# Rows of the spline tables of a graph network padded from 130 to 131 floats

## The edit

A row of the spline tables, `ZW`, is 131 floats instead of 130, the last one unused. As 131 has no factor up to 16 but 1, a DMA of one row is no longer cut into 13 pieces of 10 floats. Four slots of 8 rows of 131 floats don't fit into `ring` (4,160 floats per partition), so the fourth slot of the spline layers moves behind the two side buffers in `accS`. The copy that fills the table in SBUF and the memset of the ones take the new row width.

```diff
--- before.py
+++ after.py
@@ -43,7 +43,7 @@
 LN_EPS = 1e-5
 SB = BLOCKS + 1
 TABLES = 4
-ZW = 2 * (D + 1)
+ZW = 2 * (D + 1) + 1
 USED = GB * AC
 HCH = SCH // 2
 SIDE = 2
@@ -312,7 +312,10 @@
 
             w = WIDTH[kind]
 
-            home, j = (ring, j) if j < 8 else (linN, j - 8) if j < 14 else (hN, j - 14)
+            if kind == "spline" and j == 3:
+                home, j = accS, 2
+            else:
+                home, j = (ring, j) if j < 8 else (linN, j - 8) if j < 14 else (hN, j - 14)
             v = home[:, j * CH * w:(j + 1) * CH * w].rearrange("p (s w) -> p s w", w=w)
             return v[:, steps, :]
 
@@ -701,7 +704,8 @@
 
                 q = n_o.next() - 1
                 a.wait_ge(p_o, q + 1)
-                st = big[:, g * (GB * ZW):(g + 1) * (GB * ZW)].rearrange("p (b k w) -> p b k w", k=2, w=D + 1)
+                st = big[:, g * (GB * ZW):(g + 1) * (GB * ZW)].rearrange(
+                    "p (b w) -> p b w", w=ZW)[:, :, 0:2 * (D + 1)].rearrange("p b (k w) -> p b k w", w=D + 1)
                 for lo, hi in ((0, 4), (4, GB)):
                     o = acc[:, 2 + 2 * (q % 2) + lo // 4, 0:(hi - lo) * 2 * D]
                     ins = A.copy(st[:, lo:hi, :, 0:D], o.rearrange("p (b k w) -> p b k w", k=2, w=D))
@@ -1373,7 +1377,7 @@
 
             def dot_layer():
 
-                ones_z = big[:, 0:BLOCKS * ZW].rearrange("p (b w) -> p b w", w=D + 1)[:, :, D:D + 1]
+                ones_z = big[:, 0:BLOCKS * ZW].rearrange("p (b w) -> p b w", w=ZW)[:, :, D:2 * (D + 1):D + 1]
                 link(V.memset(ones_z, 1.0))
                 shares(4)
                 for g in range(GROUPS):
```

## The program it belongs to

```python
def spline_conv(x, src, dst, u, W, lw, b):          # two of them, K = 2
    k = W.shape[0]
    v = u[:, 0] * (k - 1)
    i0 = jnp.clip(jnp.floor(v), 0, k - 1).astype(jnp.int32)
    frac = v - i0.astype(v.dtype)
    i1 = jnp.minimum(i0 + 1, k - 1)
    Z = jnp.einsum('ni,kio->nko', x, W)
    msg = (1.0 - frac)[:, None] * Z[src, i0] + frac[:, None] * Z[src, i1]
    agg = jax.ops.segment_sum(msg, dst, num_segments=x.shape[0])
    cnt = jax.ops.segment_sum(jnp.ones_like(dst, dtype=x.dtype), dst, num_segments=x.shape[0])
    out = agg / jnp.maximum(cnt, 1.0)[:, None]
    return out + x @ lw + b
...
edge_index = jnp.stack([src, dst])                   # 200,000 edges, dst sorted; x is 6250 x 64
x = _layernorm(x + _L0_gnn_ref(x, edge_attr_64, ..., src, dst), axis=-1)
x = _layernorm(x + _L1_gnn_ref(x, src, dst, L1_gnn_W1, L1_gnn_W2), axis=-1)
x = _layernorm(x + _L2_gnn_ref(x, edge_index, edge_weight1, ...), axis=-1)   # spline_conv, relu, twice
x = _layernorm(x + _L3_gnn_ref(x, edge_index, node_vec, L3_gnn_W), axis=-1)
```

## Where the time went without the edit

| | |
|---|---|
| time, median of 3 | 15,422.61 us (15,411.63 to 15,429.17) |
| profiled execution | 15,418.16 us, span 15,416.3 us |
| busy: PE, PEld, DVE, ACT, POOL | 57%, 54%, 40%, 7%, 66% |
| granted TensorE clock, mean | 0.513 |
| DMA q0 (GpSimd's queue) | 490,464 packets, 426.68 MB, 19.1% of 16 engines |
| DMA q10 | 110,624 packets, 2.36 MB, 0.4% of 16 engines |
| chain that ended last | POOL 37%, ACTq 32%, issue 17%, DMA 7%, PE 4%, DVE 2% |

### Its profile

How to read it: one execution, slowest core, us unless ns; L and a number is a source line. 1 busy time by engine, 2 the same in 40 slices (tenths; PEclk the granted TensorE clock), 3 DMA queues, 4 the chain that set the end, 5 groups by cost and what they waited for, 6 DMA issues and landing times.

```text
span 15416.3 us, 197557 instructions
## 1 busy us (share of the span) xinstructions
PE 8753.4 (57%) x40810; PEld 8320.0 (54%) x40811; DVE 6133.3 (40%) x11803; ACT 1101.0 (7%) x2838; POOL 10116.1 (66%) x9679
## 2 busy tenths in 40 slices
PE   3666565777757777767427714770674144444443
PEld 3556565767747767666426614660664144444443
DVE  3444454555545555543213302330332143333334
ACT  1222220000000000000000000000000000000000
POOL 5777757777757777567517723771675078888887
PEclk5555555555555555555555555555555555555555
DMA  4433422222222222222102201220221044454444
GB/s 84 87 76 77 87 54 51 55 52 49 58 42 48 59 49 55 44 56 55 38 14 55 55 16 34 55 55 10 44 55 38 13 67 71 71 72 71 71 71 73
DMA packets 1111765, 842.49 MB, mean 55 GB/s; under 512 B 727603, under 2 KB 852097, under 8 KB 1110779
## 3 DMA queue, kind: packets, MB, share of 16 engines
q0 software_dynamic: 490464, 426.68, 19.1%
q1 hardware_dynamic: 510203, 409.34, 10.2%
q10 hardware_dynamic: 110624, 2.36, 0.4%
HBM read 761.71 MB, written 75.49 MB: 54 GB/s over the span
## 4 chain that ended last, share of the span: by engine, by line
POOL 37%; ACTq 32%; issue 17%; DMA 7%; PE 4%; DVE 2%; POOLq 0%; ACT 0%; DVEq 0%; SPq 0%
ACTq L784 27%; POOL ring L597 14%; POOL linN L597 11%; POOL sums L642 9%; DMA sums<-ring,idxb 7%; ACTq L357 6%; POOL hN L597 3%; PE acc L963 2%; PE acc L1038 0%; PE acc L973 0%; PE acc L977 0%; PE acc L923 0%; POOL big L583 0%; DMA efs<-eft_dram 0%; PE acc L905 0%
## 5 line engine op out<-in xcount | busy, mean ns | idle before, releaser
L607 POOL DMA_INDIRECT ring<-tabS,idxb x3168 | 2989.0, 944 | 2843.0 <-issue 1824.9
L1450 DVE TENSOR_TENSOR hot<-sm,relC 128x1024 f32<-128x1024 f32 x1010 | 1236.3, 1224 | 5000.3 <-PE acc L977 3808.2
L597 POOL DMA_INDIRECT ring<-tab,idxb x2496 | 2367.2, 948 | 1087.6 <-issue 759.8
L642 POOL DMA_INDIRECT sums<-ring,idxb x1616 | 2495.9, 1544 | 570.0 <-issue 451.3
L963 PE MATMUL acc<-msg,hot 128*128 128x68 f32 (+1 forms) x9696 | 2006.3, 407 | 125.8 <-DVE msg L1580 113.3
L963 PEld LDWEIGHTS acc<-msg,hot 128*128 128x128 f32 x9696 | 1984.9, 319 | 171.6 <-issue 171.4
L973 PE MATMUL acc<-ring,hot 128*128 128x65 f32 x6336 | 1452.4, 421 | 1092.9 <-DMA ring<-tabS,idxb 1084.6
L597 POOL DMA_INDIRECT linN<-tab,idxb x1776 | 1675.8, 944 | 541.4 <-issue 541.4
L973 PEld LDWEIGHTS acc<-ring,hot 128*128 128x128 f32 x6336 | 1382.0, 330 | 1161.5 <-issue 1161.5
L1038 PE MATMUL acc<-dstN,hot 128*128 x6464 | 1439.7, 423 | 421.8 <-DVE hot L1444 416.6
L1038 PEld LDWEIGHTS acc<-dstN,hot 128*128 128x128 f32 x6464 | 1398.8, 331 | 475.0 <-issue 470.5
(11 more groups left out here) (274 smaller groups left out, 6441.5 us busy)
## 6 DMA issues: line engine op xcount, KB each, us to landing
relrow<-rel_d SPq DMA_DIRECT2D x808, 256.0 KB
ring<-keyR_d SPq DMA_DIRECT2D x202, 512.0 KB, 4.9
accS<-tabS SPq DMA_DIRECT2D x4096, 0.5 KB
accS<-tabS ACTq DMA_DIRECT2D x4096, 0.5 KB
efs<-eft_dram SPq DMA_DIRECT2D x202, 256.0 KB
ring<-tabS,idxb POOLq DMA_INDIRECT x3168
ring<-tab,idxb POOLq DMA_INDIRECT x2496, 2.4
linN<-tab,idxb POOLq DMA_INDIRECT x1776
```

The source lines that it names most:

```text
L597: pool.indirect_dma_start(slot(kind, j)[:, r, :], None, table, bass.IndirectOffsetOnAxis(ap=idxb[:, j, r:r + 1], axis=0)).then_inc(g_row[j ...
L607: pool.indirect_dma_start(slot(kind, j % use)[:, r, :], None, table, bass.IndirectOffsetOnAxis(ap=idxb[:, j, r:r + 1], axis=0)).then_inc(g ...
L642: pool.indirect_dma_start(sums_d[t], bass.IndirectOffsetOnAxis(ap=idxb[:, j, r:r + 1], axis=0), sums_out[:, j, r * D:(r + 1) * D], None, c ...
L1450: V.tensor_tensor(hot[:, j % 2, :].rearrange("p (s n) -> p s n", n=P), iotaS.unsqueeze(1).to_broadcast([P, CH, P]), relC[:, ds(k0, CH)].un ...
```

## Expected

GpSimd's gathers were to bound the spline layers: 3,928 us against 5,653 us, 1,725 us less, with 60 us given back, taking 15,422.61 us to 13,760 us, range 13,690 to 14,600.

## Timing with the edit

The edit saved 11.0% of the run time.

The changed kernel takes 13,726.92 us (median of 3 runs, 13,721.89 to 13,732.52), against 15,422.61 us before: a ratio of 0.8901, 95% interval 0.8881 to 0.8922, or 1,696 us less.

A forecast was written before the change was run, and what follows sets the result against it.

The forecast's parts named there:

- TensorE's whole idle time for side rows: Spline layers: TensorE's 1,708.5 us idle for side rows, 427 us at each of four places, was the time to win.
- The price of a one-piece issue: SyncE's and ScalarE's queues: a single-row DMA issue with one descriptor falls from 0.78 us to 0.25 to 0.35 us.
- The length of a side chunk: Side queues: at 0.3 us per issue a chunk falls from 1,385 to about 893 us, index loads and register steps unchanged.
- The threshold: Side queues: to free a leg of its 427 us wait, the issue must fall by 0.42 us, to 0.37 us.
- The middle case: Side queues: the issue falls only to 0.6 us, saving four times 190 us, and the time is 14,660 us.
- What bounds the layers afterwards: Spline layers: GpSimd's gathers at 1.24 us each set the pace, 3,928 us against 5,653 us between side issues before.
- 60 us given back: Spline layers: 60 us of the saving lost to starts and gathers that no longer run ahead during a wait.
- The way it might have been slower: Gathers: whole rows on one DMA engine delay each by 0.05 us, issue stays 0.78 us, 15,580 us; slower 0.03.

## Review

### Why the prediction was right, and what it mis-sized

The prediction was 13,760 us in a range of 13,690 to 14,600; the change took the kernel from 15,422.61 to 13,726.92 us. Some words used below: most chunks of 1,024 edges are gathered by GpSimd; a side chunk is one whose table rows SyncE's or ScalarE's queue fetches one by one; a leg is the stretch of 96 gathered chunks after which TensorE takes up two side chunks; a piece is one of the equal parts into which a DMA cuts its row.

**The main cause.** In each spline layer the queues of SyncE and ScalarE fetched side chunks by 1,024 DMAs of one table row. An issue took 785 to 787 ns while the 130-float row went as 13 pieces, a side chunk 1,385 us, its leg of main chunks about 952 us, and TensorE sat idle for the difference four times, 1,708.5 us in all. With 131 floats a row is one piece and the issue 223 to 234 ns; that idle time is zero. It is shown from both sides: with the padding kept but 130 of the 131 floats moved the kernel took 15,405.8 us (0.9995 of before, interval 0.9985 to 1.0004), and the unpadded kernel with 127 floats moved, one piece, took 13,732.75 us (0.8908 of before). The row pitch and the fourth gather slot, which the change moved to another tile, had no effect that can be measured.

**That TensorE's whole idle time for side rows would go, and that this was the gain: right.** GpSimd's idle time before its spline gathers fell by 1,693.3 us, the time by 1,696 us. The Trainium skill, in "DMA: Bandwidth & Descriptors", section "Why a DMA increments its semaphore by 16 and not by 1", says that software can split a contiguous row by its largest factor up to 16. The trace agrees: 13 pieces for 130 floats and 1 for 131 (26 and 2 packets per row on ScalarE's queue), and in two more runs the packets are those of 2 pieces for 122 floats, 4 for 124, 7 for 119 and 16 for 128, and of 7 for 7 and 1 for 61, 31 and 17.

**The price of a one-piece issue: just below the estimate, and near by luck of the rows chosen.** I estimated 0.25 to 0.35 us from other cheap issues (252 ns, 333 ns) and it was 0.223 and 0.234 us on the two queues. That those issues move far more was no argument: with rows fetched in part, one piece of 68 to 244 bytes took 223 ns as one of 524 did, while two pieces took 607 ns.

**The length of a side chunk: mis-sized.** I forecast 893 us, holding the loads of the node indices (one per four rows) and the small steps fixed; it was 667 us. Two terms shrank besides the median issue: on ScalarE's queue the index load from 757 to 507 ns, and the first issue behind a load from 1.27 us to 0.455 us, each worth about 0.06 us per row. Per row the time fell by 1.352 - 0.652 = 0.70 us, of which the issue's 0.564 us is only four fifths. This had no effect on the kernel's time, since anything under the 952 us of a leg is hidden.

**The threshold: too strict.** I said that the issue must fall to 0.37 us to free a leg. With 128 floats moved, in 16 pieces, the issue took 0.552 us and the leg already had no wait, because the row took 0.884 us and the chunk 905 us; a leg is free once the row takes under 952 / 1,024 = 0.93 us. The step that failed is the same one, a saving counted on the issue alone: there the index load took 310 ns for 757 and no issue over 777 ns, so that the row fell by 0.468 us, of which the median issue's 0.235 us is half. The middle case that I had priced, an issue of 0.6 us that saves 190 us in each leg, held for two pieces, where the index load stayed at 761 ns: with 607 ns the first leg waited 240.8 us, 180 us less than the 421.2 us of the same leg before.

**What bounds the layers afterwards: right, and the error of 33 us lies mostly in the stretch before.** The forecast was GpSimd's gathers at 0.94 + 0.30 us, 3,928 us for 3,168 of them, and 60 us given back, 3,988 us. From the first to the last gather the two layers now take 10,599.4 - 6,595.8 = 4,004 us, 16 us more. But for the kernel before I took the stretch between the side issues, 5,653 us, while its gathers ran from 6,606.0 to 12,294.3 us, 5,688 us, which is 35 us more. Less the 16 us, and with a first gather that now starts 10 us earlier, this makes 29 of the 31 us by which the gain, 1,696 us, exceeded my 1,665. With the row DMAs and their index loads left out altogether the kernel took 13,725.46 us, so nothing that can be measured is left to gain on these queues while GpSimd sets the pace.

**The way it might have been slower** was that whole rows on one DMA engine would delay each gather by 0.05 us. It did not occur: one gather took 944 ns before and after, and GpSimd's idle time before the gathers into `ring` is the same with the row DMAs (910.6 us) and without them (914.4 us).

### What to carry to other kernels

Where a queue issues many small DMAs, read the median duration of one issue and the time per item, and multiply by the count: here 1,024 x 1.35 us stood against a 952 us leg. For a contiguous row look at its number of elements: a count whose only factor up to 16 is 1 went as one piece in every run here, and a pad of one element replaced 13 pieces by one; 2 pieces still cost 607 ns of the 787 ns of 13. Price a saving by the whole time per item and not by the issue alone, as what stands between the issues shrank here too. The gain ends where the next bound begins: once its chunk fits into the stretch that hides it, a further saving on such a queue is worth nothing.

### What the runs showed of the hardware that I had not expected

- For a DMA of one row whose address stands in a register, the price of an issue against the number of pieces is a step and then a slow rise: 223 ns for 1, 607 for 2, 622 for 4, 732 for 7, 787 for 13, and 552 for 16, below all the others but one. Why 16 is cheaper than 2 was not tried. The number of packets does not set the price by itself: between 13,000 and 14,000 us of the kernel before, SyncE's queue issues only 67 loads of `relrow` and 67 of `ring`, 19,521 packets or 146 per DMA, and such an issue of `relrow` took a median of 333 ns. The Trainium skill, in "DMA: Bandwidth & Descriptors", section "Why a DMA increments its semaphore by 16 and not by 1", says that a DMA on fewer than 16 engines leaves the rest of the semaphore's 16 to the sequencer, which would fit that order; but a row in one piece also uses fewer than 16 and is the cheapest, so this alone does not explain the runs.
- The load of four indices on ScalarE's queue took a median of 757 ns behind issues in 13 pieces, 761 ns behind 2, 507 ns behind 1 and 310 ns behind 16. It does not follow the length of the issue: it is shortest behind issues of 552 ns and longer behind issues of 223 ns. The Trainium skill, in "DMA: Bandwidth & Descriptors", section "Latency and other measured facts", puts the floor of such a load at about 600 ns; the traces show medians of 507 and 464 ns on the two queues with one piece and 310 and 300 ns with 16, and the measurement decides.
- The issue that follows a load on ScalarE's queue took 1.27 us with 13 pieces and 0.455 us with one, well above the median of its kind, while with 16 pieces no issue took over 777 ns. So with 16 pieces the load is at its shortest and the issue behind it is like the others; what lengthens the two in the other cases stays open.
